# The first layer's mix split over two stages, with 14 weight sums taken earlier and 64 unread matmuls, in a two-layer recurrent network on eight cores

## The chip, the cores and the metric

One Trainium2 chip, all 8 NeuronCores. Each core takes one of the 8 sequences (2048 tokens, 1024 features) through both layers by itself, with its own copy of all weights; the cores exchange nothing. The metric is the device time of the slowest core, in microseconds (us); lower is better.

## The reference

```python
# layer 0
xn = layernorm(x)
xs = g*roll_half(xn) + (1-g)*xn          # the mix: token t with token t + 1024 (mod 2048)
xm = layernorm(xs)*ln_w + ln_b
k, v = xm @ key_w.T, xm @ value_w.T      # N = 64 each
s = scan(exp(-exp(tf)*k)*v, decay=exp(td)) @ output_w.T
h = gelu(xn @ ternary(W1).T + b1)        # W1: 4096 x 1024
x = x + s * silu(h @ ternary(W2).T + b2) # W2: 1024 x 4096
# layer 1
xn = layernorm(x)                        # bitlinear: int8-rounded activations, ternary weights
dt, b, c = softplus(bitlinear(xn, Wdt)), *split(bitlinear(xn, Wx))
y = prefix*cumsum(dt*b/prefix_shift)*tanh(c)
x = x + y * silu(xn @ ternary(weight).T)
# ternary(w): scale = mean(|w|), clip(round(w/scale), -1, 1)
```

Every ternary weight needs the mean of |w| over its whole matrix first: W1, W2 and the three matrices of layer 1 are each summed before the first of their blocks can be rounded.

## The kernel before, in words

The kernel is written by hand: each engine has its own program, ordered as written, and semaphores tie them together. Activations lie transposed (features on the partitions) in four groups of 512 tokens (`G = 4`), each of `DC = 8` chunks of 128 features. W1 and W2 are 32 blocks each (`J`), layer 1's matrices together 32 blocks of 128 x 1024.

1. **Norm.** 16 tiles of x come in. VectorE takes statistics (`stat`, `nmr`), ScalarE normalises (L914), TensorE transposes, VectorE evacuates (`evac`).
2. **Mix.** 32 steps n, four groups a of eight chunks. GpSimd makes the half product (`mix_a`, L1139), VectorE the mixed chunk `xs` (`mix_b`, L612), ScalarE its square `sqx` (L948), TensorE multiplies both (L405 to L407) into two PSUM banks that hold key, value, mean and mean square. `post(a, st)` in four parts on ScalarE and VectorE turns a group's banks into `states`; VectorE's last part is a scan (L657). Beside this, ScalarE takes 12 of the 16 sums of |W1| (`abs1`, L923) and VectorE four (`abs1d`, L662), as W1 (16 MB, resident) arrives. Then `scale` gives W1's scale.
3. **ffn1(0).** For each block p: ScalarE rounds (`tern1`, L955), VectorE clips to FP8 (`clip1`, L687), TensorE does 8 matmuls (L428), ScalarE the gelu (L968). VectorE also sums |W2| (`absw`, L698), whose 32 blocks pass through a ring of 11 staging slots.
4. **ffn1(1).** 32 blocks of TensorE on group 1, while ScalarE rounds W2 (`tern`, L961) and VectorE clips it (`clip`, L694). The last `KEEP = 11` blocks of W2 stay in the ring from the summing; the other 21 are loaded again.
5. **ffn2(0).** 8 passes of 32 matmuls (L442), each followed by silu (L989), the product with the attention output (L451, L714), and the residual sum (L716), which needs a tile of x (`xring`) loaded by SP's queue and a free slot of three. The 32 blocks of layer 1's weights are loaded and summed here, in turn by VectorE (L698) and ScalarE (L999).
6. **ffn2(1)** with the second norm of group 0 woven in (`ln2_at`) and layer 1's weights loaded again and rounded; then for groups in turn layer 1 (L465), ffn1(2), ffn2(2) and so on to the end.

All loads and stores of SP go through one queue in program order, and a load that waits for its slot holds up those behind it. `SLOT` gives the slot of every load, `free` the wait before it.

## Time and profile before

| | us |
|---|---|
| three timed runs | 961.73, 961.80, 963.93 |
| median | 961.8 |
| the profiled execution | 960.71 |
| its span, slowest core (core 6) | 958.0 |
| spans of the 8 cores | 948.5 to 958.0 |
| TensorE busy, of the span | 800.5 (84%) |
| VectorE busy | 675.7 (71%) |
| ScalarE busy | 629.6 (66%) |

The profiled execution is 1.1 us shorter than the median of the timed runs, and its span is 2.7 us shorter than its own time. All rows are those of core 6; times count from the start of its span. PE is TensorE's matmul side, PEld its weight loads, DVE VectorE, ACT ScalarE, POOL GpSimd, SPq the queue of SyncE.

### The profile page before, as it was taken

The numbers are of one execution on the slowest core, as the hardware profiler recorded it, in microseconds if no ns is written. First come the engines' busy times: TensorE is split into PE (matmuls) and PEld (weight loads), VectorE is DVE, ScalarE is ACT, GpSimd is POOL, SyncE is SP. The second block draws the span as 40 slices with busy tenths as digits, with TensorE's granted clock in tenths as the row PEclk, the third lists the DMA queues.
The fourth block names the chain that finished last, engine by engine and source line by source line (L and its number), as shares of the span: only waits on it lengthen the run. The fifth ranks groups of instructions, "written<-read, shape, count | busy, mean of one in ns | idle before, by whom it ended". The sixth has DMA issues, their size and how long they took to land.

```text
span 958.0 us, 11482 instructions; the slowest of 8 cores (948.5 to 958.0 us)
## 1 busy us (share of the span) xinstructions
PE 800.5 (84%) x3798; PEld 361.3 (38%) x3798; DVE 675.7 (71%) x1098; ACT 629.6 (66%) x780; POOL 107.2 (11%) x102
## 2 busy tenths in 40 slices
PE   1576579999997999999979999999999854777861
PEld 1521134444443444443434544444444422333320
DVE  4877789744435674778865548888453888899996
ACT  3479689899444784888865447877452555756563
POOL 0033200000000000111110001211100121222222
PEclk9955579999999999999989999999999967799896
DMA  8998159289897686431130231111012101111222
GB/s 238 350 347 292 54 151 327 100 241 292 243 302 247 190 210 202 122 66 34 22 67 12 67 99 23 13 21 23 12 56 67 34 11 21 13 22 23 24 24 31
DMA packets 34553, 112.38 MB, mean 117 GB/s; under 512 B 4224, under 2 KB 4480, under 8 KB 33216
## 3 DMA queue, kind: packets, MB, share of 16 engines
q1 hardware_dynamic: 29600, 101.17, 33.8%
q0 software_dynamic: 4896, 10.49, 8.6%
q8 instruction: 31, 0.51, 0.2%
q14 instruction: 26, 0.21, 0.1%
HBM read 93.82 MB, written 17.83 MB: 117 GB/s over the span
## 4 chain that ended last, share of the span: by engine, by line
PE 41%; ACT 20%; DVE 18%; issue 10%; DMA 8%; SPq 2%; POOL 0%; DVEq 0%; ACTq 0%; POOLq 0%
PE ps L442 15%; PE ps L428 11%; PE ps L465 10%; ACT stage L961 5%; DMA outT<-xring 4%; ACT hqb L968 3%; DVE l_all L729 2%; DVE l_all L753 2%; PE ps L492 2%; DMA xtile<-x 2%; DVE l_all L761 2%; DMA stage<-l1p 2%; DVE l_all L747 1%; DVE l_all L724 1%; ACT L1058 1%
## 5 line engine op out<-in xcount | busy, mean ns | idle before, releaser
L465 PE MATMUL ps<-xslot,l1q 128*128 128x512 bf16 x1024 | 244.4, 400 | 25.1 <-ACT l_all L1061 24.9
L428 PE MATMUL ps<-xslot,w1q 128*128 128x512 bf16 x1024 | 228.2, 384 | 11.4 <-ACT hqa L968 4.1
L442 PE MATMUL ps<-hqb,w2q 128*128 128x512 bf16 x768 | 179.4, 385 | 7.3 <-ACT hqb L968 7.3
L465 PEld LDWEIGHTS ps<-xslot,l1q 128*128 128x128 fp8e4 x1024 | 103.3, 102 | 159.8 <-issue 54.0
L428 PEld LDWEIGHTS ps<-xslot,w1q 128*128 128x128 fp8e4 x1024 | 100.5, 99 | 136.5 <-issue 20.1
L1143 POOL TENSOR_TENSOR l_all<-l_all 128x512 f32<-128x512 f32 x32 | 52.4, 1638 | 588.3 <-ACT l_all L1061 561.3
L442 PEld LDWEIGHTS ps<-hqb,w2q 128*128 128x128 fp8e4 x768 | 72.8, 99 | 91.7 <-issue 17.4
L961 ACT ACTIVATE stage<-stage,scl 128x1024 int32<-128x1024 f32 x64 | 71.9, 1137 | 0.9 <-DVE scl L847 0.9
L698 DVE TENSOR_REDUCE absc<-stage 128x1 f32<-128x1024 f32 x48 | 57.8, 1211 | 13.4 <-DMA stage<-l1p 13.4
L1055 ACT ACTIVATE l_all<-l_all 128x512 f32<-128x512 f32 x32 | 20.2, 630 | 67.8 <-DVE l_all L735 67.8
L989 ACT ACTIVATE sgate<-ps,vp 128x512 f32<-128x512 f32 x32 | 21.9, 684 | 62.5 <-PE ps L442 61.5
L968 ACT ACTIVATE hqb<-ps,vp 128x512 bf16<-128x512 f32 x96 | 60.8, 688 | 1.5 <-PE ps L428 1.2
L442 PE MATMUL ps<-hqa,w2q 128*128 128x512 bf16 x256 | 56.5, 379 | 0.0
L1052 ACT ACTIVATE l_all<-l_all 128x512 f32<-128x512 f32 x32 | 20.2, 630 | 48.9 <-DVE l_all L730 48.9
L694 DVE TENSOR_SCALAR w2q<-stage 128x1024 fp8e4<-128x1024 int32 x32 | 22.2, 694 | 35.2 <-ACT stage L961 35.2
L1148 POOL DMA_DIRECT2D outT<-l_all x32 | 28.1, 878 | 165.7 <-DVE l_all L765 165.7
L380 PE MATMUL ps<-identb,xtok 128*128 128x128 bf16 x128 | 15.5, 296 | 32.9 <-ACT xtok L914 32.2
L1058 ACT ACT_TABLE_LOAD x32 | 41.1, 1283 | 0.6
L714 DVE TENSOR_TENSOR sgate<-ps,sgate 128x512 f32<-128x512 f32 x32 | 21.9, 685 | 26.6 <-PE ps L451 25.8
L716 DVE TENSOR_TENSOR xring<-sgate,xring 128x512 f32<-128x512 f32 x32 | 22.1, 692 | 25.6 <-DMA xring<-xT 24.7
L1051 ACT ACT_TABLE_LOAD x31 | 39.8, 1283 | 0.6
L694 DVE TENSOR_SCALAR l1q<-stage 128x1024 fp8e4<-128x1024 int32 x32 | 21.9, 686 | 25.3 <-ACT stage L961 25.3
(147 smaller groups left out, 1188.3 us busy)
## 6 DMA issues: line engine op xcount, KB each, us to landing
stage<-l1p SPq DMA_DIRECT2D x58, 512.0 KB, 6.8
stage<-w2p SPq DMA_DIRECT2D x53, 512.0 KB, 10.4
w1f<-w1p SPq DMA_DIRECT2D x8, 2048.0 KB, 38.7
xtile<-x SPq DMA_DIRECT2D x16, 512.0 KB, 15.9
xring<-xT SPq DMA_DIRECT2D x32, 256.0 KB, 4.7
outT<-xring SPq DMA_DIRECT2D x32, 256.0 KB, 2.5
outT<-l_all POOLq DMA_DIRECT2D x32, 256.0 KB, 4.7
xnspill<-xslot POOLq DMA_DIRECT2D x1, 1024.0 KB, 5.9
```

The costliest lines, as they stand in the source:

```text
L428: m = e.matmul(bank(b), w1q[p][:, c * 128:(c + 1) * 128], X[g][:, c, :], start=(c == 0), stop=(c == DC - 1))
L442: m = e.matmul(bank(4 + c % 2), w2q[j][:, c * 128:(c + 1) * 128], hq(g)[j][:], start=(T == 0), stop=(T == J - 1))
L465: m = e.matmul(bank(w), l1q[4 * c + w][:, d * 128:(d + 1) * 128], src[:, d, :], start=(d == 0), stop=(d == DC - 1))
L694: e.tensor_scalar(dst[:], stg[SLOT[tern_src(T)]].bitcast(I32)[:], 1.0, -1.0, Alu.min, Alu.max, saturate=False)._wait_ge(s_tw, T + 1).then_ ...
L698: e.tensor_reduce(absc[:, col:col + 1], stg[SLOT[key]][:], AxX, Alu.add, apply_absolute_value=True)._wait_ge(s_S[SLOT[key]], CNT[key]).the ...
L716: e.tensor_add(xr[i % 3][:], sg[i % 2][:], xr[i % 3][:])._wait_ge(s_t, i + 1).then_inc(s_x1, 1)
L961: e.activation(stg[k].bitcast(I32)[:], stg[k][:], Act.Copy, scale=wrec[nm])._wait_ge(s_S[k], CNT[key]).then_inc(s_tw, 1)
L968: e.activation(hq(g)[p][:], bank(b), Act.Gelu, bias=b1v[:, p:p + 1])._wait_ge(s_f1, q + 1).then_inc(s_gelu, 1)
L1051: e.activation(L["z"], L["z"], Act.Exp, bias=bdt[:, s:s + 1])._wait_ge(s_z, k + 1).then_inc(s_ez, 1)
L1058: e.activation(cbuf[k % 2], cbuf[k % 2], Act.Tanh, bias=bx[:, 8 + s:9 + s])._wait_ge(s_ct, k + 1).then_inc(s_tanh, 1)
L1143: e.tensor_mul(L["gt"], L["h"], L["gt"])._wait_ge(s_gate, k + 1).then_inc(s_hg, 1)
L1148: e.dma_start(out=outT[c * 128:(c + 1) * 128, g * GW:(g + 1) * GW], in_=cbuf[k % 2], accum_op=Alu.add)._wait_ge(s_y, k + 1).then_inc(s_acc ...
```

## The change

- The mix runs in two places: groups 0 and 1 (16 steps) where it was, groups 2 and 3 (16 steps) inside ffn1(1), one step in each block from `MP = 8` on for VectorE and from block 10 to 25 for TensorE. There VectorE makes the square as well (`sq_b`, L638 of the new kernel). The tiles of `post` move from the region of stage slots 3 to 5 to that of slots 8 to 10.
- ScalarE's sums of |W1| begin inside the norm: four of the 12 there, one after each of the last four pairs of tiles.
- After each of the first 16 steps TensorE does four more matmuls of 128 x 512 into a bank that nobody reads.
- 14 of the 32 sums of layer 1's weights move from ffn2(0) to ffn1(1), all to VectorE, through slots 5 and 6; the other 18 are shared as before.
- `KEEP` falls from 11 to 8: 24 blocks of W2 are loaded again instead of 21, through five slots, and the ring in ffn1(0) has 8 slots.
- `SH` moves the second norm of group 0 two quarter passes later in ffn2(1). `setup_b` and its matmuls come one or two steps earlier in the norm, and ffn2(0) waits for the last states only at its third pass.

```diff
-        KEEP = 11
+        KEEP = 8
+        MP = 8
+        NB = 14
+        ABSP = [12 + (4 * i) // 3 for i in range(NB)]
+        EARLY = (6, 5) * 7
 ...
+        SH = (0, 2, 0, 0)
+        POSTP = {MP + 11: (2, 1), MP + 19: (3, 1)}
+        POSTQ = {MP + 10: (2, 0), MP + 11: (2, 2), MP + 18: (3, 0), MP + 19: (3, 2)}
 ...
             for T in range(KEEP, J):
                 load("t2", T, w2p, w2_block(T))
-            for i in range(9):
+                for i in range(NB):
+                    if ABSP[i] - 1 == T:
+                        load("a1", i, l1p, l1_block(i))
+            for i in range(NB, NB + 9):
                 load("a1", i, l1p, l1_block(i))
+            e.wait_ge(s_kvm, 32)
+            e.wait_ge(s_absd, NB)
 ...
-            for n in range(32):
 ...
+            for n in range(2 * DC):
+                kv(n)
+                for k in range(4):
+                    e.matmul(bank(6 if n < DC else 3), identb[:], X[0][:, k, :], start=True, stop=True)
 ...
             for p in range(J):
                 ffn1(1, p)
-            e.wait_ge(s_dp, 4 * G)
-            e.wait_ge(s_stb, G)
-            e.wait_ge(s_ow, 1)
+                if MP + 2 <= p < MP + 2 + 2 * DC:
+                    kv(2 * DC + p - MP - 2)
+            e.wait_ge(s_dp, 4 * 3)
 ...
-            for T in range(J):
-                clip(T)
+            for p in range(J):
+                if p in POSTP:
+                    post(*POSTP[p])
+                if MP <= p < MP + 2 * DC:
+                    mix_b(2 * DC + p - MP)
+                    sq_b(2 * DC + p - MP)
+                if p >= 2:
+                    clip(p - 2)
+                if p in POSTQ:
+                    post(*POSTQ[p])
+                if p in ABSP:
+                    i = ABSP.index(p)
+                    absw(l1_col(l1_block(i)), ("a1", i), s_absd)
+            clip(30)
+            clip(31)
 ...
+            for q in range(8):
+                norm1(q)
+                if q >= 4:
+                    abs1(q - 4)
+            for n in range(2 * DC):
+                sq(n)
+                if n in (8, 10, 12, 14):
+                    post(0, (n - DC) // 2)
+                if n % 2 and n < 15:
+                    abs1(4 + n // 2)
+            post(1, 0)
+            abs1(11)
+            post(1, 1)
 ...
             tern1(0)
             tern1(1)
+            post(1, 2)
             for p in range(J):
                 if p + 2 < J:
                     tern1(p + 2)
-                if p < 3:
-                    post(G - 1, p + 1)
+                if p == 1:
+                    post(1, 3)
                 gelu(0, p)
             for p in range(J):
                 gelu(1, p)
-                if p == 0:
+                if p == MP + 10:
+                    post(2, 0)
+                if p == MP + 18:
+                    post(3, 0)
 ...
+                if p == 2:
                     e.wait_ge(s_scd, 2)
-                tern(p)
+                if p >= 2:
+                    tern(p - 2)
 ...
+            tern(30)
+            tern(31)
+            e.wait_ge(s_kvm, 32)
```

On TensorE, at the end of the mix, the order was (`xs` and `sqx` are the two buffers of the mixed chunk and its square, `kvp` and `oned` their weights, `scl` the sums for the scale):

```order
L405 MATMUL ps<-xs_260,kvp 128x512
L406 MATMUL ps<-xs_260,oned 64x512
L407 MATMUL ps<-sqx_264,oned 64x512
L410 MATMUL ps<-scl,onesf 128x1
L428 MATMUL ps<-xslot_204,w1q_44 128x512 x8
```

and is now:

```order
L399 MATMUL ps<-xs_260,kvp 128x512
L400 MATMUL ps<-xs_260,oned 64x512
L401 MATMUL ps<-sqx_264,oned 64x512
L425 MATMUL ps<-xslot_204,identb 128x512 x4
L428 MATMUL ps<-scl,onesf 128x1
L446 MATMUL ps<-xslot_204,w1q_44 128x512 x8
```

The four matmuls of L425 stand behind every step, also behind the last, ahead of the scale.

On ScalarE, at the start of ffn1(0), the last group's `post` stood between roundings and gelus:

```order
L932 ACTIVATE at_msq<-ps 64x512
L955 ACTIVATE w1f<-w1f,scl 128x1024 x3
L934 ACTIVATE at_rs<-at_rs,sm 64x512
L935 ACTIVATE at_rs<-at_rs 64x512
L968 ACTIVATE hqa_76<-ps,vp 128x512
L955 ACTIVATE w1f<-w1f,scl 128x1024
L937 ACTIVATE at_kr<-at_kr,sm 64x512
L968 ACTIVATE hqa_77<-ps,vp 128x512
```

Now it is group 1's, and its three logarithms and exponentials all stand before the first gelu:

```order
L977 ACTIVATE at_rs<-at_rs,sm 64x512
L978 ACTIVATE at_rs<-at_rs 64x512
L999 ACTIVATE w1f<-w1f,scl 128x1024 x2
L980 ACTIVATE at_kr<-at_kr,sm 64x512
L999 ACTIVATE w1f<-w1f,scl 128x1024
L1012 ACTIVATE hqa_76<-ps,vp 128x512
```

On VectorE, in ffn1(1), clips of W2 followed each other:

```order
L694 TENSOR_SCALAR w2q_142<-stage_217 128x1024
L694 TENSOR_SCALAR w2q_143<-stage_218 128x1024
L694 TENSOR_SCALAR w2q_144<-stage_208 128x1024
L694 TENSOR_SCALAR w2q_145<-stage_209 128x1024
L694 TENSOR_SCALAR w2q_146<-stage_210 128x1024
```

The same place now, in the blocks with a step of the mix, some of them with a sum of layer 1's weights (L723) as well:

```order
L634 SCALAR_TENSOR_TENSOR xs_259<-xslot_206,sm,mixt_261 128x512
L638 TENSOR_TENSOR sqx_263<-xs_259 128x512
L719 TENSOR_SCALAR w2q_142<-stage_210 128x1024
L723 TENSOR_REDUCE absc<-stage_214 128x1
L634 SCALAR_TENSOR_TENSOR xs_260<-xslot_206,sm,mixt_262 128x512
L638 TENSOR_TENSOR sqx_264<-xs_260 128x512
L719 TENSOR_SCALAR w2q_143<-stage_211 128x1024
L723 TENSOR_REDUCE absc<-stage_213 128x1
```

A clip of W2 now stands behind a mix, a square and, in 14 of the blocks, ahead of a sum.

## Rows read from the trace of the kernel before

**Rows 1.** Windows: stretch, busy of PE, PEld, DVE, ACT, POOL, clock, DMA, GB/s.

```profile
75.00:100.00 25.00, 16.70 (x38) 3.53 (x36) 20.59 (x23) 21.20 (x32) 9.23 (x12) 0.50 0.71 238
...
150.00:175.00 25.00, 25.00 (x117) 11.35 (x116) 25.00 (x30) 24.95 (x31) 0.00 (x0) 1.00 0.93 313
275.00:300.00 25.00, 23.70 (x107) 9.98 (x105) 8.51 (x10) 9.38 (x17) 0.00 (x0) 1.00 1.00 319
```

**Rows 2.** Timeline, norm and mix; columns: start, us, engine, line, operation.

```profile
48.42 2.37 ACT L914 ACTIVATE xtok<-xtile,rs 128x1024 bf16<-128x1024 f32 x2 [2.78 <-DVE rs L584]
...
53.90 1.13 ACT L948 ACTIVATE sqx<-xs 128x512 bf16<-128x512 bf16 x2
...
57.19 0.61 PE L405 MATMUL ps<-xs,kvp 128*128 128x512 bf16 x1
...
57.72 0.64 PE L406 MATMUL ps<-xs,oned 128*64 128x512 bf16 x1
```

**Rows 3.** Groups by line, 0 to 210 us: count, busy, mean ns, idle before.

```profile
L698 DVE TENSOR_REDUCE absc<-stage 128x1 f32<-128x1024 f32 x32 | 38.7, 1209 | 0.0
...
L612 DVE SCALAR_TENSOR_TENSOR xs<-xslot,sm,mixt 128x512 bf16<-128x512 bf16 x32 | 26.8, 843 | 9.0 <-PE ps L407 8.3 <-POOL mixt L1139 0.6
...
L948 ACT ACTIVATE sqx<-xs 128x512 bf16<-128x512 bf16 x32 | 18.8, 618 | 11.4 <-DVE xs L612 11.4
...
L657 DVE TENSOR_TENSOR_SCAN at_st<-sm,at_kv 64x512 f32<-64x512 f32 x4 | 5.6, 1406 | 0.3
...
L648 DVE TENSOR_TENSOR at_vr<-ps,at_rs 64x512 f32<-64x512 f32 x4 | 2.8, 693 | 0.1
```

**Rows 4.** Timeline of ACT in the mix: two sums, four apart.

```profile
86.56 1.90 ACT L923 ACTIVATE absdump<-w1f 128x2048 bf16<-128x2048 f32 x1
...
103.26 1.90 ACT L923 ACTIVATE absdump<-w1f 128x2048 bf16<-128x2048 f32 x1
```

**Rows 5.** Timeline, end of the mix and start of ffn1(0).

```profile
117.90 0.16 DVE L678 RECIPROCAL scl<-scl 128x1 f32<-128x1 f32 x1
...
120.18 5.16 PE L428 MATMUL ps<-xslot,w1q 128*128 128x512 bf16 x16 [2.51 <-DVE w1q L687]
...
127.84 1.28 ACT L968 ACT_TABLE_LOAD   x1
...
132.00 5.20 PE L428 MATMUL ps<-xslot,w1q 128*128 128x512 bf16 x12 [4.14 <-ACT hqa L968]
```

**Rows 6.** Windows around the start of ffn1(0), columns as in Rows 1.

```profile
122.00:124.00 2.00, 2.00 (x8) 0.75 (x6) 1.76 (x3) 1.94 (x3) 0.00 (x0) 0.66 0.40 156
130.00:132.00 2.00, 0.00 (x0) 0.03 (x1) 2.00 (x4) 2.00 (x4) 0.00 (x0) 0.54 0.00 0
```

**Rows 7.** Chain of waits: a warm run of 32 matmuls (start, us, what).

```profile
570.03 6.91 PE ps L428 x32
```

**Rows 8.** Timeline, start of ffn1(1).

```profile
184.66 7.71 PE L428 MATMUL ps<-xslot,w1q 128*128 128x512 bf16 x35
...
187.18 1.14 ACT L961 ACTIVATE stage<-stage,scl 128x1024 int32<-128x1024 f32 x1
```

**Rows 9.** Timeline of PE, ffn2(0) and ffn2(1).

```profile
239.91 13.98 PE L442 MATMUL ps<-hqa,w2q 128*128 128x512 bf16 x64
253.82 0.39 PE L451 MATMUL ps<-states,owb 64*128 64x512 bf16 x1
254.14 7.08 PE L442 MATMUL ps<-hqa,w2q 128*128 128x512 bf16 x32
...
304.15 0.52 PE L451 MATMUL ps<-states,owb 64*128 64x512 bf16 x1 [3.21 <-ACT sgate L989]
304.59 5.12 PE L442 MATMUL ps<-hqb,w2q 128*128 128x512 bf16 x16
...
327.41 0.61 PE L492 MATMUL ps<-identb,xn1tok_a 128*128 128x128 bf16 x8 [1.53 <-ACT xn1tok_a L1027]
```

**Rows 10.** Timeline of DVE in ffn2(0).

```profile
288.05 0.69 DVE L716 TENSOR_TENSOR xring<-sgate,xring 128x512 f32<-128x512 f32 x1 [10.27 <-DMA xring<-xT]
```

More of the change, by code:

```diff
@@ L240, in act_abs @@
         def act_abs(i):
-            return i % 2 == 1
+            return i >= NB and i % 2 == 1
         def n_abs(i, act):
@@ L330, in _ @@
                 load("t2", T, w2p, w2_block(T))
-            for i in range(9):
+                for i in range(NB):
+                    if ABSP[i] - 1 == T:
+                        load("a1", i, l1p, l1_block(i))
+            for i in range(NB, NB + 9):
                 load("a1", i, l1p, l1_block(i))
+            e.wait_ge(s_kvm, 32)
+            e.wait_ge(s_absd, NB)
             for i in range(3):
@@ L335, in _ @@
             for s in range(DC):
-                for i in range(9 + 4 * s, min(32, 13 + 4 * s)):
+                for i in range(NB + 9 + 3 * s, min(32, NB + 12 + 3 * s)):
                     load("a1", i, l1p, l1_block(i))
@@ L374, in _, with kv @@
             e.wait_ge(s_const, 80)
+            def kv(n):
+                a, c = n // DC, n % DC
+                kb = 4 + 2 * (a % 2)
+                if c == 0:
+                    if a >= 2:
+                        e.wait_ge(s_dp, 4 * (a - 1))
+                    else:
+                        e.wait_ge(s_d0, 2)
+                st, sp = c == 0, c == DC - 1
+                e.wait_ge(s_xs, n + 1)
+                e.matmul(bank(kb), kvp[:, c * 128:(c + 1) * 128], xs[n % 2][:], start=st, stop=sp)
+                e.matmul(bank(kb + 1)[0:N, :], oned[:], xs[n % 2][:], start=st, stop=sp)
+                e.matmul(bank(kb + 1)[N:128, :], oned[:], sqx[n % 2][:], start=st, stop=sp)._wait_ge(s_sq, n + 1).then_inc(s_kvm, 1)
             for n in range(16):
@@ L663, in abs1d @@
                     s_w1in[i // 2], 16).then_inc(s_ab1d, 1)
-            for n in range(2, 32):
-                a, c = n // DC, n % DC
-                mix_b(n)
-                if a and c in (1, 3, 5):
-                    post(a - 1, (c - 1) // 2)
-                if n in (6, 14, 22, 30):
-                    abs1d(n // 8)
+            for q in range(8):
+                stat(2 * q)
+                if q:
+                    nmr(q - 1)
+                stat(2 * q + 1)
+                if q >= 2:
+                    evac(2 * q - 4)
+                    evac(2 * q - 3)
+                if q == 4:
+                    setup_a()
+                    e.tensor_copy(owb[:], owf[:])._wait_ge(s_owin, 16).then_inc(s_ow, 1)
+                if q == 5:
+                    setup_b()
+            nmr(7)
+            mix_b(0)
+            evac(12)
+            mix_b(1)
+            evac(13)
+            evac(14)
+            evac(15)
+            for n in range(2, 2 * DC):
+                mix_b(n)
+                if n in (9, 11, 13):
+                    post(0, (n - 9) // 2)
+                if n in (3, 7, 12):
+                    abs1d((n - 3) // 4)
+            post(1, 0)
+            abs1d(3)
+            post(1, 1)
             def scale(n, k, src, numel, eps, op1):
@@ L901, in _, with norm1 @@
             e.activation(etf, tfv, Act.Exp).then_inc(s_a0, 1)
-            for q in range(8):
+            def norm1(q):
                 kk = 2 * (q % 2)
@@ L939, in post @@
                     e.activation(states[:, a * GW:(a + 1) * GW], AT["st"][:], Act.Copy)._wait_ge(s_dp, 4 * a + 4).then_inc(s_stb, 1)
[L941 to L952 removed]
+            for q in range(8):
+                norm1(q)
[7 more added lines that the diff above has]
+                    abs1(4 + n // 2)
+            post(1, 0)
+            abs1(11)
+            post(1, 1)
             def tern1(p):
@@ L972, in _ @@
             tern1(1)
+            post(1, 2)
             for p in range(J):
@@ L1066, in _ @@
             for c in range(DC):
-                for i in range(4 * c, 4 * c + 2):
+                for i in range(NB + 3 * c, min(32, NB + 3 * c + 1)):
                     if act_abs(i):
@@ L1073, in _ @@
                     cast(0, c - 3)
-                for i in range(4 * c + 2, 4 * c + 4):
+                for i in range(NB + 3 * c + 1, min(32, NB + 3 * c + 3)):
                     if act_abs(i):
```

116 lines of the change are left out of this document (47 added, 69 removed).

## The prediction

> **What bounds the kernel now.** I read the busy shares by slice first, then windows, then the groups of lines, the timeline of each seam, and the chain of waits. From 150 us on TensorE is close to full; the first 130 us are not its time. In the mix (75 to 100 us) ScalarE is busy 21.20 of 25 us and VectorE 20.59, TensorE runs at 0.50 of its full clock (1.2 of 2.4 GHz), and the DMA share has already dropped to 0.71 because W1 has landed [rows 1]. So W1's scale waits for ScalarE's and VectorE's work, not for data. Four sums of |W1| and eight mix steps take 103.26 - 86.56 = 16.7 us [rows 4], 2.09 us a step, and half of the 32 steps have nothing to do with W1's scale or with ffn1(0). In ffn1(0) and ffn1(1) a block needs 1.73 us on each of three engines: TensorE eight matmuls at 6.91/32 = 0.216 us [rows 7], VectorE and ScalarE likewise full in ffn1(0) (25.00 and 24.95 of 25) [rows 1]. ffn1(1) leaves VectorE mostly free. In ffn2(0) TensorE is stopped by transfers: DMA share 1.00 at 319 GB/s [rows 1], VectorE 10.27 us idle for one tile of x [rows 10], and at the end TensorE idle for 3.21 us and slow after it [rows 9].
>
> **The change, part by part.** The sum is made on the profiled execution, 960.7 us, which is 1.1 us under the median of 961.8.
>
> *Norm, later by 5.8.* Four sums of 1.90 (2.0 with the read of the accumulator) follow the last four pairs of tiles on ScalarE. It has gaps of 2.78 us there [rows 2], so the first sum fits. With it a pair costs ScalarE about 0.5 + 2.37 + 2.0 us and 0.5 for the hand-over of the factors, 5.4 against 4.7 that VectorE needs; over the last pairs that adds 3.7, and the last sum stands ahead of the first square, 2.1. The first square moves from 53.90 [rows 2] to 59.7. `setup_b` and the cast of the output weights only change places.
>
> *First mix to scale.* Eight steps with `post` cost 16.7 [rows 4]; the first eight have no `post` (3.3 of ScalarE), 13.4. I add 1.5 for a cold start. Then come the mean square 0.6, the twelfth sum 2.0, logarithm and exponential 1.3, VectorE's two products 1.4 [rows 3], the scale 1.3. Together 59.7 + 13.4 + 1.5 + 16.7 + 6.6 = 97.9, where 117.90 stood [rows 5]. The first matmul of ffn1(0) follows 2.28 later, as now: 100.2 instead of 120.18. **-20.0.**
>
> *The unread matmuls.* Warm, a step of the mix costs TensorE twice 0.32 (from one product of 64 rows to the next start, 253.82 to 254.14 [rows 9], the nearest row) and four times 0.216: 1.5 us under 2.09, hidden behind ScalarE. Cold, 0.53 + 0.57 for the step [rows 2], four times 0.43 (12 in 5.20 [rows 5]) and 0.13 for the change of weights, 2.95: longer than 2.09, so TensorE would be the bound. While it is cold it is without a pause, which is how it was each time the clock rose: ffn1(0) started cold at 120.18 and was at full clock within the window 122 to 124 (0.66) [rows 5, 6]. So I expect two or three cold steps, the 1.5 above, then a warm clock into ffn1(0). If the clock were warm anyway, they cost nothing.
>
> *ffn1(0).* Now 64.5 us (120.18 to 184.66 [rows 5, 8]) for 32 x 1.73 = 55.3. The 9.2 more are the `post` of group 3 among the gelus, with table loads of 1.28 [rows 5], 4.14 us of idle TensorE, and two cold starts (clock 0.54 after the idle time [rows 6]). Afterwards all exponentials stand ahead of the first gelu, one load is left, but between the first and second clip VectorE still does `kv`, a copy and a scan (0.74 + 0.14 + 1.41 [rows 3]), waits about 1.2 for ScalarE, and does one sum of |W2|, 1.2. TensorE idles 3.7 us; 1.3 for a clock that may fall. 60.3. **-4.2.** The ring of 8 slots is not short: a block of 0.5 MB takes 1.6 us at 313 GB/s [rows 1], a turn of the ring 13.8.
>
> *ffn1(1) and the first pass of ffn2(0).* Now 184.66 to 246.9 (half of 13.98 after 239.91 [rows 8, 9]), 62.2 us. Afterwards, from ffn1(1)'s start: VectorE follows ScalarE's roundings up to the clip of block 5, at 8 x 1.73 + 0.6 + 1.14 + 0.7 = 16.3. Then 16 steps of a mix, a square and a clip. A mix is 0.84 as it stands beside GpSimd's [rows 3], 0.76 queued. A clip is 0.6: a clip and a sum of |W| fill VectorE in 1.73 [rows 1], and the sum is 1.21, 1.13 queued [rows 3]. The square on VectorE has no row. Its upper bound is the float product of the same length, 0.69 [rows 3], its lower one half of that, 0.35; I take 0.6 as the nearest row is the product. That is 1.97 x 16 = 31.5, less the last clip 0.6, plus nine sums 10.2, plus `post` of group 2 (three products, 0.74, 0.14, scan: 4.3), plus 0.8 waiting for its logarithm. TensorE's last product follows 0.6 later: 63.1. The end is ScalarE's: six gelus queued 3.4, eight roundings at 1.14 [rows 8] 9.1, `post` of group 3 3.3, two table loads 2.6, 1.7 until its block is there, the last clip 0.7: 20.9. The first pass of ffn2(0) takes its weights as they are clipped and ends with them, at 84.0. **+21.8.** By engine alone it would be less: ScalarE 55.3 + 11.8 = 67.1, TensorE 55.3 + 16 x 0.64 + 6.9 = 72.4. These are the lower bound; the upper one is lock-step, below. TensorE's own 10 us for the products thus lie beside the waits.
>
> By the Trainium skill's page VectorE: DVE Perf Modes, section The perf-mode tier table, `tensor_tensor` on 16-bit operands runs at twice the rate of 32-bit ones; the square would then be about 0.4 (an estimate from the page), and the result about 3 us lower. No row here shows such a product.
>
> *ffn2(0), passes 2 to 8.* Now 246.9 to 304.59 [rows 9], 57.7. 18 blocks of layer 1 pass there instead of some 26 and the tiles of x come ahead of nine fewer; 7 x (6.91 + 0.32) + 1.2 for the last hand-overs = 51.8. **-5.9.** The third-pass wait for the last states is not felt: group 3's scan ends before the first pass does. *ffn2(1):* the idle 3.21 ahead of it goes and with it the cold start, 16 matmuls in 5.12 instead of 3.45 [rows 9, 7]: **-1.7**; the second norm comes two quarter passes later, so the wait of 1.53 for it [rows 9] goes: **-1.5**. Its last piece, the row of scales, still stands four quarter passes ahead of layer 1. The spill of group 3 on GpSimd's queue moves from 116 to some 225 us, nobody waits. After that nothing changes, and no gain is lost, since each stage there starts when TensorE's previous one ends.
>
> Sum: -20.0 - 4.2 + 21.8 - 5.9 - 1.7 - 1.5 = -11.5. 960.7 - 11.5 = 949.2, and 1.1 to the median: **950.3 us**.
>
> **The rivals.**
>
> *Lock-step in ffn1(1).* VectorE's mix n waits for TensorE's product n-2, TensorE's blocks for gelus, ScalarE's `post` for VectorE and GpSimd's half product for the mix before it. If each of 16 steps pays one more hand-over of 0.5, it is +8: 958. For it: before, the mix never reached its engines' own rates (VectorE 20.59 of 25 [rows 1]). Against: three banks and two steps' lead. Part of this is in my 84.0.
>
> *SP's queue.* The 24 loads of W2 now turn in five slots and stand behind the sums' loads, each of which waits for the sum two before it. In blocks with no sum (15, 19, 23) the load of the next has to wait a block longer. A block of W2 late by 3 us twice: 956. The DMA rate speaks against it: 38 blocks of 0.5 MB at 313 GB/s [rows 1] are 64 us of 77.
>
> *The cold mix, the one on the other side.* If the clock stays at 0.50 through the first mix, the 16 steps cost 16 x 2.95 = 47.2 on TensorE instead of 31.6, and ffn1(0) starts cold (1.3): 950.3 + 16.9 = 967. It decides once a step is over 2.09. For it: the mix ran at 0.50 from 50 us on although TensorE counted as busy for 16.70 of 25 us [rows 1]. Against: the pauses of that mix vanish while TensorE is the bound. The Trainium skill's page TensorE: Matmul & The Clock Gate, section A second HAM failure mode: psum-queue depth-cycling, describes a stream of N=512 matmuls in groups whose small pauses make the clock go up and down; by that rule part of this loss would come even if the clock rises once.
>
> *Absorbed.* If ffn1(1) grows by all that the opening gains, the change is the rest, about -1: 961. And *better*: a square at 0.35 and a norm that hides its sums give 943.
>
> **How the numbers follow.** Forecast 0.50 (its own range 943 to 957), lock-step 0.17, queue 0.08, cold 0.10, absorbed 0.07, better 0.08. A measurement tells about 0.3%, 2.9 us. Faster takes the forecast, the better case and nearly all of the first two rivals, 0.81; within 0.3% absorbed and a part of lock-step, 0.09; slower the cold mix, 0.10. The range leaves out the cold mix and the far end of the better case: 940 to 961.
>
> **What would show it.** First square near 60 us; clock 1.0 from about 67 us; first matmul of ffn1(0) near 100 and of ffn1(1) near 161; TensorE waiting for VectorE's square from block 18 on; first pass of ffn2(0) ending near 244; first of ffn2(1) near 295. A clock of 0.50 beyond 75 us, a start of ffn1(0) after 110, or idle time ended by a load of W2 would show a rival right. A first pass that ends after 252 makes the prediction wrong.

## The result, and the profile after

The changed kernel takes 965.6 us (median of 11 runs, 962.0 to 983.6) where the one before takes 961.7 in the same comparison: a ratio of 1.0043, 95% interval 1.0030 to 1.0056. That is slower by 0.4%. The prediction was 950.3, faster, with a range up to 961: wrong in sign and outside the range. (In some executions the cores of one die ran at a lower clock and the time was some per cent longer: such runs count in the medians and extremes here and below, and not in the ratios.) The profiled execution is 965.3 us long (slowest core 5, span 963.7).

The opening does what was forecast. Granted clock (PEclk) and DMA share by stretches, where [rows 1] stood:

```profile
core 5: us, PE busy (x) PEld busy (x) DVE busy (x) ACT busy (x) POOL busy (x), PEclk, DMA share, GB/s
60.00:65.00 5.00, 4.68 (x12) 1.13 (x12) 1.62 (x3) 3.66 (x7) 0.69 (x1) 0.50 1.02 354
65.00:70.00 5.00, 5.00 (x24) 1.79 (x23) 4.23 (x5) 4.46 (x6) 2.46 (x3) 0.97 1.00 334
70.00:80.00 10.00, 9.97 (x44) 3.31 (x43) 7.38 (x8) 9.46 (x15) 4.49 (x6) 1.00 0.99 342
80.00:90.00 10.00, 7.94 (x31) 2.47 (x28) 8.45 (x9) 7.99 (x12) 1.75 (x2) 1.00 0.89 291
...
160.00:190.00 30.00, 30.00 (x140) 12.60 (x139) 19.40 (x29) 24.58 (x30) 9.89 (x9) 1.00 0.55 161
190.00:230.00 40.00, 33.28 (x139) 12.33 (x137) 31.57 (x44) 24.92 (x30) 10.87 (x9) 0.91 0.85 261
230.00:250.00 20.00, 9.63 (x38) 3.80 (x37) 12.50 (x16) 15.25 (x18) 0.00 (x0) 0.83 0.93 287
```

TensorE's clock is at 0.50 (1.2 GHz) in a stretch in which it is busy for 4.68 of 5 us, and at 0.97 and then 1.00 (2.4 GHz) in the next ones; ffn1(0) begins at 99.17 us where it was 120.18 [rows 5]. From 190 us on TensorE loses time, 6.7 of 40 us and then 10.4 of 20, while the DMA share is 0.85 and 0.93. Its pauses between 190 and 265 us, with what ended each:

```profile
core 5 of [0, 1, 2, 3, 4, 5, 6, 7], span 963.7 us
start us, us, engine line op out<-in xcount [idle before <-releaser]
200.38 0.38 PE L399 MATMUL ps<-xs,kvp 128*128 128x512 bf16 x1 [1.70 <-DVE xs L634]
...
210.02 0.58 PE L399 MATMUL ps<-xs,kvp 128*128 128x512 bf16 x1 [4.09 <-DVE xs L634]
...
232.06 1.89 PE L446 MATMUL ps<-xslot,w1q 128*128 128x512 bf16 x8 [1.24 <-ACT hqb L1012]
243.07 3.39 PE L446 MATMUL ps<-xslot,w1q 128*128 128x512 bf16 x8 [9.13 <-ACT hqb L1012]
263.37 0.58 PE L469 MATMUL ps<-states,owb 64*128 64x512 bf16 x1 [3.09 <-ACT sgate L1054]
263.88 8.42 PE L460 MATMUL ps<-hqa,w2q 128*128 128x512 bf16 x32
...
272.56 7.08 PE L460 MATMUL ps<-hqa,w2q 128*128 128x512 bf16 x32
```

Each of these pauses names an engine. Behind the two largest stand loads in whole or in part: of the 4.09 us at 210.02, VectorE spends 1.59 waiting for the load of an early sum, and the rest in that sum and in `post(2, ·)`. Follow the 9.13 us back. Block 31 wants the bank of gelu 28, which ScalarE gives at 242.24; ahead of it ScalarE stands in `post(3, ·)`, and there waits for VectorE, 2.02 and 2.47 us:

```profile
235.23 0.72 ACT L977 ACTIVATE at_rs<-at_rs,sm 64x512 f32<-64x512 f32 x1 [2.02 <-DVE at_rs L646]
...
240.12 0.81 ACT L980 ACTIVATE at_kr<-at_kr,sm 64x512 f32<-64x512 f32 x1 [2.47 <-DVE at_kr L650]
240.95 1.28 ACT L1012 ACT_TABLE_LOAD   x1
242.24 0.69 ACT L1012 ACTIVATE hqb<-ps,vp 128x512 bf16<-128x512 f32 x1
```

VectorE in turn stands in two early sums whose load has not landed, 3.39 and 2.95 us, just ahead of the two pieces of `post` that ScalarE asks for:

```profile
232.77 1.22 DVE L723 TENSOR_REDUCE absc<-stage 128x1 f32<-128x1024 f32 x1 [3.39 <-DMA stage<-l1p]
...
234.51 0.68 DVE L646 TENSOR_TENSOR at_rs<-ps,at_msq 64x512 f32<-64x512 f32 x1
...
238.15 1.22 DVE L723 TENSOR_REDUCE absc<-stage 128x1 f32<-128x1024 f32 x1 [2.95 <-DMA stage<-l1p]
239.40 0.68 DVE L650 TENSOR_TENSOR at_kr<-ps,at_rs 64x512 f32<-64x512 f32 x1
```

In ffn1(1) as a whole (158 to 247 us) the waits for loads, with their number and the longest, are on this core (on cores 0 and 3 they are about 8 to 9 and 3 to 4 us):

```profile
DVE absc L723 <- DMA stage<-l1p: 12.0, 7, 3.4
...
ACT stage L1005 <- DMA stage<-w2p: 9.1, 4, 3.5
```

After that a second kind shows: the third pass of ffn2(0) waits 3.09 us for ScalarE's evacuation of the first one (`sgate`, L1054), which stands behind two sums of |W| that wait for their own loads:

```profile
255.97 1.06 ACT L1064 ACTIVATE absdump<-stage 128x1024 bf16<-128x1024 f32 x1 [4.57 <-DMA stage<-l1p]
...
260.08 1.06 ACT L1064 ACTIVATE absdump<-stage 128x1024 bf16<-128x1024 f32 x1 [2.96 <-DMA stage<-l1p]
...
261.25 1.28 ACT L1054 ACT_TABLE_LOAD   x1
262.54 0.69 ACT L1054 ACTIVATE sgate<-ps,vp 128x512 f32<-128x512 f32 x1
```

The slowest core exaggerates (at the end of this stretch it is some 5 us later than the median core), so the experiments are read from landmarks of ScalarE's timeline, each the median over the eight cores of the profiled execution: the first and the last gelu of ffn1(1), the first evacuation of ffn2(0) ("evac 0"), the first of ffn2(1) ("evac 1"). Each landmark is from one execution: the change and its repetition e13 differ by 0.8 us in evac 0 and by less in the others. Time is the median of the runs, the ratio is to the kernel before in the same comparison.

| kernel | first gelu | last gelu | between | evac 0 | evac 1 | time | ratio, 95% interval |
|---|---|---|---|---|---|---|---|
| before | 185.6 | 239.1 | 53.5 | 248.9 | 311.2 | 961.7 | |
| the change | 159.8 | 242.6 | 82.8 | 257.8 | 312.1 | 965.6 | 1.0043 (1.0030 to 1.0056) |
| e1_split_only | 159.5 | 231.8 | 72.3 | 250.4 | 315.8 | 968.3 | 1.0060 (1.0044 to 1.0076) |
| e2_no_dummies | 158.6 | 241.8 | 83.2 | 256.6 | 310.5 | 961.9 | 0.9992 (0.9976 to 1.0008) |
| e3_no_early_loads | 159.6 | 234.4 | 74.8 | 249.8 | 305.8 | 956.1 | 0.9940 (0.9919 to 0.9961) |
| e4_before_dummies | 186.6 | 240.1 | 53.5 | 250.8 | 312.6 | 963.4 | 1.0013 (0.9998 to 1.0028) |
| e5_silu_first | 160.2 | 242.4 | 82.2 | 249.2 | 308.5 | 961.2 | 0.9993 (0.9977 to 1.0009) |
| e6_queue_place | 160.4 | 245.2 | 84.8 | 261.4 | 316.7 | 966.1 | 1.0051 (1.0038 to 1.0063) |
| e7_eight_early | 159.8 | 232.4 | 72.6 | 247.0 | 307.2 | 957.9 | 0.9963 (0.9951 to 0.9975) |
| e8_post3_last | 160.9 | 244.0 | 83.1 | 261.3 | 314.7 | 964.3 | 1.0037 (1.0022 to 1.0051) |
| e9_combined | 158.9 | 232.2 | 73.3 | 237.8 | 297.7 | 951.4 | 0.9897 (0.9877 to 0.9916) |
| e10_ten_early | 157.5 | 236.8 | 79.3 | 243.0 | 302.4 | 952.3 | 0.9894 (0.9875 to 0.9913) |
| e11_combined_dummies | 159.7 | 233.1 | 73.4 | 238.7 | 299.5 | 950.8 | 0.9884 (0.9864 to 0.9904) |
| e12_before_silu_first | 186.1 | 239.6 | 53.5 | 246.5 | 312.9 | 963.4 | 1.0019 (1.0006 to 1.0033) |
| e13_change_again | 159.7 | 242.6 | 82.9 | 258.6 | 312.8 | 965.4 | 1.0051 (1.0032 to 1.0071) |
| e14_no_dummies_again | 158.2 | 242.3 | 84.1 | 257.2 | 311.4 | 964.7 | 1.0035 (1.0017 to 1.0053) |
| e15_combined_no_early | 157.8 | 230.0 | 72.2 | 235.5 | 315.8 | 969.6 | 1.0091 (1.0075 to 1.0107) |
| e16_half_loads | 160.3 | 239.3 | 79.0 | 255.3 | 309.6 | 962.0 | 1.0001 (0.9986 to 1.0016) |

So the change is 25.8 us ahead at ffn1(1), 3.5 behind at its last gelu, 8.9 behind at evac 0 and 0.9 behind at evac 1.

### The profile page after: what moved, and what is told of

It reads as the page before. It is cut to its first block, busy times and chain, and to the rows that moved or that the text cites. A ratio compares the mean times of both kernels' runs of the same rounds, so it can differ in the third digit from the quotient of the medians.

```text
span 963.7 us, 11596 instructions; the slowest of 8 cores (949.1 to 963.7 us)
## 1 busy us (share of the span) xinstructions
PE 803.9 (83%) x3862; PEld 365.2 (38%) x3862; DVE 688.7 (71%) x1121; ACT 615.9 (64%) x752; POOL 114.4 (12%) x102
## 4 chain that ended last, share of the span: by engine, by line
PE 45%; DVE 19%; ACT 14%; issue 11%; DMA 8%; SPq 2%; POOL 0%; DVEq 0%; ACTq 0%; POOLq 0%
PE ps L460 19%; PE ps L446 11%; PE ps L483 10%; DMA stage<-l1p 4%; ACT stage L1005 3%; DMA w1f<-w1p 3%; DVE l_all L767 2%; DVE l_all L791 2%; PE ps L510 2%; DVE l_all L799 2%; SPq L277 1%; DVE l_all L785 1%; DVE l_all L762 1%; ACT L1123 1%; DVE l_all L763 1%
## 5 line engine op out<-in xcount | busy, mean ns | idle before, releaser
L483 PE MATMUL ps<-xslot,l1q 128*128 128x512 bf16 x1024 | 245.2, 401 | 25.2 <-ACT l_all L1126 25.0
L446 PE MATMUL ps<-xslot,w1q 128*128 128x512 bf16 x1024 | 232.3, 385 | 17.7 <-ACT hqb L1012 13.8
L460 PE MATMUL ps<-hqb,w2q 128*128 128x512 bf16 x768 | 176.8, 382 | 7.3 <-ACT hqb L1012 7.3
L483 PEld LDWEIGHTS ps<-xslot,l1q 128*128 128x128 fp8e4 x1024 | 103.6, 102 | 160.4 <-issue 54.9
L446 PEld LDWEIGHTS ps<-xslot,w1q 128*128 128x128 fp8e4 x1024 | 98.4, 99 | 144.3 <-issue 37.7
L723 DVE TENSOR_REDUCE absc<-stage 128x1 f32<-128x1024 f32 x55 | 66.3, 1209 | 19.8 <-DMA stage<-l1p 19.8
L1054 ACT ACTIVATE sgate<-ps,vp 128x512 f32<-128x512 f32 x32 | 21.9, 686 | 88.6 <-PE ps L460 88.5
L1206 POOL TENSOR_SCALAR mixt<-xslot,sm 128x512 f32<-128x512 bf16 x32 | 32.1, 1007 | 185.6 <-DVE w2q L719 86.7
L999 ACT ACTIVATE w1f<-w1f,scl 128x1024 int32<-128x1024 f32 x32 | 36.3, 1138 | 2.7 <-DVE scl L703 2.7
```

What stands on the lines that cost most here:

```text
L446: m = e.matmul(bank(b), w1q[p][:, c * 128:(c + 1) * 128], X[g][:, c, :], start=(c == 0), stop=(c == DC - 1))
L460: m = e.matmul(bank(4 + c % 2), w2q[j][:, c * 128:(c + 1) * 128], hq(g)[j][:], start=(T == 0), stop=(T == J - 1))
L483: m = e.matmul(bank(w), l1q[4 * c + w][:, d * 128:(d + 1) * 128], src[:, d, :], start=(d == 0), stop=(d == DC - 1))
L723: e.tensor_reduce(absc[:, col:col + 1], stg[SLOT[key]][:], AxX, Alu.add, apply_absolute_value=True)._wait_ge(s_S[SLOT[key]], CNT[key]).the ...
L999: e.activation(w1f[p].bitcast(I32), w1f[p], Act.Copy, scale=wrec["w1"]).then_inc(s_tw1, 1)
L1206: e.tensor_scalar(mixt[n % 2][:], X[(a + 2) % G][:, c, :], gsig[:, c:c + 1], 1.0, Alu.mult, Alu.mult).then_inc(s_mt, 1)
```

## The experiments

**Early sums away** (e1_split_only). `NB = 0`, the passes of ffn2(0) take four sums each:

```diff
-        NB = 14
+        NB = 0
...
-                for i in range(NB + 3 * c, min(32, NB + 3 * c + 3)):
+                for i in range(NB + 4 * c, min(32, NB + 4 * c + 4)):
```

> The changed kernel without the 14 early sums: all 32 sums of layer 1's weights stand in the eight passes of ffn2(0) again, four in a pass, split between VectorE and ScalarE; the split mix and the dummy matmuls stay. Theory L (the early sums and their loads starve VectorE and ScalarE in ffn1(1), where they add 14 blocks of 512 KB to W2's): ffn1(1) and the first pass of ffn2(0), 95.2 us now, fall to 80 to 86, no idle time of TensorE over 2 us ahead of block 31, passes 2 to 8 take 57 to 60; total 951 to 957. Rival H (the hand-overs of post(2) and post(3) between ScalarE and VectorE hold the gelus whatever the loads do): ffn1(1) and that pass stay at 90 or more, the 9.13 us of block 31 stays above 5, total 962 to 967.

Theory L is right on ffn1(1), which is 10.5 us shorter, and wrong on the total, which is higher, above both ranges: from evac 0 to evac 1 it takes 65.4 us instead of 54.3. What early sums cost in ffn1(1), the passes give back, and more. Rival H falls with the idle time of block 31, which shrinks from 9.13 to 2.49 us although `post(3, ·)` stands where it did.

**The further matmuls away** (e2_no_dummies).

```diff
-                for k in range(4):
-                    e.matmul(bank(6 if n < DC else 3), identb[:], X[0][:, k, :], start=True, stop=True)
```

> The changed kernel without the four further matmuls in each chunk of the first mix. If the step of the mix is set by the round of VectorE, ScalarE and TensorE and three cold matmuls (3 x 0.43 us) still fit beside the 1.52 us step: the scale matmul comes at 96 to 100 us instead of 96.08, total 965 to 969. Rival (the warm clock shortens every step by the halved matmuls of the chain): steps of 1.9 to 2.1 us, scale matmul at 102 to 106, total 972 to 976.

The total is lower than either expectation, and the landmarks say why it need not be higher: the first gelu of ffn1(1) comes 1.2 us earlier, although the clock is at half in most of the mix. The slowest core of this run is warm up to 70 us; the other seven stand at 0.50 from 60 to 90 us:

```profile
core 7: us, PE busy (x) PEld busy (x) DVE busy (x) ACT busy (x) POOL busy (x), PEclk, DMA share, GB/s
60.00:65.00 5.00, 3.49 (x12) 0.95 (x11) 3.91 (x4) 5.00 (x9) 1.72 (x2) 0.91 0.99 338
65.00:70.00 5.00, 2.71 (x9) 0.82 (x9) 4.07 (x6) 5.00 (x8) 3.31 (x4) 1.00 1.01 341
70.00:80.00 10.00, 7.37 (x17) 1.61 (x16) 7.06 (x10) 8.63 (x13) 4.04 (x6) 0.56 1.00 346
80.00:90.00 10.00, 4.89 (x12) 1.06 (x11) 7.34 (x8) 8.63 (x12) 1.51 (x2) 0.50 0.82 270
```

So the three cold matmuls of a step hold nobody up. The 4 us between this run and the change are looked at again below.

**Early sums without their loads** (e3_no_early_loads). VectorE sums part of `X[0]` instead, so 14 sums of layer 1's weights are missing (a wait for VectorE moves further down SP's queue):

```diff
-                for i in range(NB):
-                    if ABSP[i] - 1 == T:
-                        load("a1", i, l1p, l1_block(i))
...
-                    absw(l1_col(l1_block(i)), ("a1", i), s_absd)
+                    absn(l1_col(l1_block(i)), EARLY[i], s_absd)
```

> The changed kernel with the 14 early sums kept on VectorE, each over a buffer of the same size that is already there (part of slot 0 of x), and their 14 loads left out of SP's queue: so 14 of the 32 sums of layer 1's weights are not computed here. Theory L: the work of VectorE alone does not hold TensorE; ffn1(1) and the first pass 82 to 87 us, VectorE's waits for a load gone in ffn1(1), idle time ahead of block 31 under 4 us; total 952 to 957. Rival V (VectorE's added 14 x 1.2 us and the posts behind it are the bound): 91 to 95 us as now, total 961 to 965.

ffn1(1) is 8.0 of the 10.5 us shorter. So 14 more sums on VectorE cost 2.5 us, and their loads 8.0. "Loads" is two things here, for without them SP's queue also no longer waits for the slots of the early sums. ffn1(1) and the first pass of ffn2(0) together take 81.7 us on this run's slowest core (from 157.92 us to the end of 32 matmuls of the pass), just under the 82 to 87 of theory L:

```profile
231.89 6.85 PE L456 MATMUL ps<-hqa,w2q 128*128 128x512 bf16 x31
239.36 7.28 PE L456 MATMUL ps<-hqa,w2q 128*128 128x512 bf16 x33 [0.62 <-DVE w2q L715]
```

**The kernel before with the further matmuls** (e4_before_dummies). The same two lines in its mix.

> The kernel before with the four further matmuls in each of the 32 chunks of its mix. There a chunk takes 2.09 us by ScalarE, so the matmuls have room whether warm or cold. Expected: the same time within 0.3% (959 to 963), with the granted clock at 1.0 from some 15 us into the mix, worth at most the 2 us of ffn1(0)'s first block. Rival: the faster clock shortens the chunk as well, 4 us or more off the total.

The interval takes in no change, and the first gelu of ffn1(1) is 1.0 us later. The clock is at 1.00 from 60 to 118 us on the slowest core, where the kernel before had 0.50 (75 to 100 us, [rows 1]): no gain from it.

**The evacuation ahead of the sums** (e5_silu_first). ScalarE's sums of a pass go one pass later:

```diff
-                for i in range(NB + 3 * c, min(32, NB + 3 * c + 1)):
-                    if act_abs(i):
-                        absa(i)
                 if c >= 1:
                     silu(0, c - 1)
...
-                for i in range(NB + 3 * c + 1, min(32, NB + 3 * c + 3)):
+                for i in range(NB + 3 * c - 3, min(32, NB + 3 * c)) if c else ():
```

> The changed kernel with ScalarE's sums of layer 1's weights in ffn2(0) moved one pass later, behind the sigmoid-weighted evacuation (L1054) of the pass before, which they stood ahead of. Theory S (that evacuation stands behind sums that wait for their loads, so the third pass of TensorE starts late and cold): the evacuation of the first pass comes under 2 us after the pass ends instead of some 9, TensorE's idle 3.09 us ahead of the third pass and its cold pass go, ffn2(1) starts 3 to 5 us earlier against the end of ffn1(1); total 960 to 963. Rival (the passes are bound by the DMA engines in any case): the idle time only moves to a later pass, total 964 to 967.

Theory S holds: evac 0 comes 6.8 us after the last gelu instead of 15.2, evac 1 3.6 us earlier, time 4.4 lower.

**Queue order** (e6_queue_place). Each early load one place later:

```diff
-                if ABSP[i] - 1 == T:
+                if ABSP[i] == T:
```

> The changed kernel with each of the 14 early loads one place later in SP's queue, behind the next load of W2, so that W2's load does not stand behind a wait for VectorE's sum. Theory Q (the queue's order holds W2's loads): ScalarE's 9.1 us of waits for a W2 load go, ffn1(1) 4 us or more shorter, total 958 to 962. Theory B (the DMA engines are full: 34 blocks of 512 KB at some 1.75 us each are 59 us, in 20 steps of 2.4 us): the waits move from W2's loads to the sums' loads, ffn1(1) within 2 us of now, total 963 to 967.

Theory Q, that W2's loads are held by their place, falls. In the profiled run ScalarE no longer waits for a load of W2 in ffn1(1), and VectorE's waits stay:

```profile
DVE absc L723 <- DMA stage<-l1p: 11.5, 5, 3.6
```

ffn1(1) is no shorter (84.8). This moves each early load by one place only: the queue still waits 29.3 us in all for slots of early sums (44.2 in the change).

**Eight early sums** (e7_eight_early). `NB = 8`, `ABSP = (12, 14, 16, 18, 21, 23, 25, 28)`.

> The changed kernel with 8 early sums, spread over blocks 12 to 28, and 24 in the passes of ffn2(0), three in each. Theory B (bytes in a stretch): without early sums ffn1(1) took 72 us from its first gelu to its last and the passes to ffn2(1)'s first end 65, with 14 it is 83 and 54; 8 of them leave 28 blocks = 49 us for 48 us of steps, so ffn1(1) 74 to 77 and the passes 56 to 60, total 957 to 962. Rival (any early sum costs in proportion, 0.75 us each): ffn1(1) 78 to 79, total 965 to 968 between the two kernels measured.

It is not in proportion, and cheaper than theory B had it: with 8 sums ffn1(1) is as short as with none (72.6 and 72.3), and the passes take 60.2. This alone makes the change a gain, 0.37%.

**`post(3, ·)` last** (e8_post3_last). It goes behind the last gelu, rounding and clip.

> The changed kernel with post(3), the four steps of the last quarter's states, behind the last gelu, rounding and clip of ffn1(1) instead of at blocks 26 to 28. Theory P (post(3) with its two table loads stands ahead of gelu 28 and holds block 31): TensorE's idle 9.13 us ahead of block 31 falls below 3, the last gelu comes 5 us or more earlier, but the first evacuation of ffn2(0) and the loads into the three slots that post(3) frees come some 5 us later, total 961 to 965. Rival (the loads hold W2's roundings and VectorE just as long): block 31's idle time shrinks, the first pass ends no earlier, total 965 to 970.

The landmarks speak for the rival, though the total, 964.3, lies in the range of theory P: the idle time of block 31 shrinks to 3.33 us on the profiled core, the last gelu comes 1.4 us later than in the change, and TensorE waits in the first pass instead, for clips of W2 whose loads are late. The place of `post` only chose where the lateness showed:

```profile
233.75 1.89 PE L446 MATMUL ps<-xslot,w1q 128*128 128x512 bf16 x8 [3.33 <-ACT hqb L1014]
244.94 0.38 PE L460 MATMUL ps<-hqa,w2q 128*128 128x512 bf16 x1 [3.25 <-DVE w2q L719]
247.73 0.58 PE L460 MATMUL ps<-hqa,w2q 128*128 128x512 bf16 x1 [2.42 <-DVE w2q L719]
```

**The parts together** (e9_combined). `NB = 8`, sums behind the evacuation, no further matmuls, and in ffn2(0) the transfers of x ahead of layer 1's loads:

```diff
-        KEPT = (10, 0, 1, 2, 8, 9)
-        NB = 14
+        KEPT = (0, 1, 2, 8, 9, 10)
+        NB = 8
...
-                for i in range(NB + 9 + 3 * s, min(32, NB + 12 + 3 * s)):
-                    load("a1", i, l1p, l1_block(i))
                 if s >= 2:
                     xstore(s - 2)
                 if s >= 3:
                     xload(s)
+                for i in range(NB + 9 + 3 * s, min(32, NB + 12 + 3 * s)):
+                    load("a1", i, l1p, l1_block(i))
```

> Three changes to the changed kernel together: 8 early sums at blocks 12 to 28, ScalarE's sums of ffn2(0) one pass later (behind the evacuation of the pass before; the last pass takes what is left), and no further matmuls in the mix; with them the order of slots of the last six loads and of SP's queue in ffn2(0) (transfers of x ahead of layer 1's loads), so that no load waits for a sum that stands behind it. If the parts add up (8 early sums 7.7 us under the changed kernel's 965.6, the moved sums 4.4, no further matmuls 3.7, all against the common runs): 948 to 953. If they share their gain, because after the first pass the DMA engines bound the passes: 955 to 958, as with 8 early sums alone.

951.4 us, 1.0% under before. That it hits the range for parts that add up is in part luck: 3.7 us of that sum were the further matmuls, which are worth less (below), and the order of x's transfers changed along with the three parts and was not tried by itself. The first evacuation waits for nothing but its table, and the passes take 59.9 us, 1.3 us over TensorE's own time (eight passes of 7.33 us from one product with the states to the next):

```profile
233.56 3.67 ACT L1003 ACTIVATE stage<-stage,scl 128x1024 int32<-128x1024 f32 x3 [0.54 <-DMA stage<-w2p]
237.25 1.28 ACT L1052 ACT_TABLE_LOAD   x1
238.54 0.69 ACT L1052 ACTIVATE sgate<-ps,vp 128x512 f32<-128x512 f32 x1
240.17 1.06 ACT L1062 ACTIVATE absdump<-stage 128x1024 bf16<-128x1024 f32 x1 [0.94 <-DMA stage<-l1p]
```

**Ten early sums** in that kernel (e10_ten_early), `NB = 10`.

> The combined kernel with 10 early sums instead of 8, at every 1.8 blocks. Theory B: ffn1(1) then holds 30 blocks = 52 us for 48 us of steps from block 11 on, so it is 2 to 4 us longer than with 8, and the passes up to 3 us shorter; total within 3 us of the combined kernel.

ffn1(1) is 6.0 us longer, more than expected; the passes do not shorten (59.4), since TensorE bounds them already. The time is the same within the intervals, though evac 1 is 4.7 us later in the profiled execution (956.2 us, above the median of 952.3). Why so little of that reaches the end of the slowest core in the other runs is open.

**The further matmuls** in that kernel (e11_combined_dummies), and the change again with and without them on one chip (e13_change_again, e14_no_dummies_again):

> The combined kernel with the further matmuls kept. If they cost what the changed kernel without them showed (scale matmul 1.1 us earlier without them, total 3.8 us less): 3 to 5 us over the combined kernel. If that was only how the cores fell out: within 1.5 us of it.

> The changed kernel itself once more, so that it and the kernel without the further matmuls share one chip and one set of runs. Expected 964 to 967.

> The changed kernel without the further matmuls of the mix, once more, beside the change itself. If they cost what the two separate comparisons said: 3 to 5 us under it. If they cost only the 1 us that the scale matmul comes later with them, as the combined kernels with and without them say: within 1.5 us of it, 963 to 966.

With and without they overlap in both pairs (0.9884 and 0.9897; 1.0051 and 1.0035). The 4 us of the first comparison did not come again. What does come again, in all three pairs, is the delay: with the further matmuls the first gelu of ffn1(1) is 0.8 to 1.5 us later, and evac 1 1.4 to 1.8. In the combined kernel the time does not show it.

**The kernel before with the evacuation first** (e12_before_silu_first).

> The kernel before with ScalarE's sums in ffn2(0) one pass later, behind the evacuation (the last pass takes what is left). Its passes 2 to 8 wait for loads (288 to 301 GB/s from 247 us on), so theory B expects that the earlier evacuation only lets TensorE wait later: 959 to 963, the same within 0.3%. Theory S alone (the evacuation's place is worth what it saves TensorE): 3.2 us of idle time and a cold pass less, 956 to 958.

Evac 0 is 2.4 us earlier, evac 1 is 1.7 us later, and the time is 0.2% higher. The wait only moves, to the transfers of x behind layer 1's loads (VectorE), and from there to TensorE, which idles 2.54 and 5.47 us for evacuations:

```profile
287.86 0.69 DVE L716 TENSOR_TENSOR xring<-sgate,xring 128x512 f32<-128x512 f32 x1 [11.57 <-DMA xring<-xT]
```

```profile
299.68 0.37 PE L451 MATMUL ps<-states,owb 64*128 64x512 bf16 x1 [2.54 <-ACT sgate L989]
305.52 0.58 PE L451 MATMUL ps<-states,owb 64*128 64x512 bf16 x1 [5.47 <-ACT sgate L989]
```

**The combined kernel without early sums** (e15_combined_no_early).

> The combined kernel (evacuations ahead of the sums, no further matmuls, x's transfers ahead of layer 1's loads) without early sums: all 32 in the passes, four in each. Theory B (32 blocks of 1.75 us and eight transfers of x are 63 us and can start only near 236 us): ffn1(1) as short as with 8 early sums, the first evacuation near 238 us, but ffn2(1)'s first end at 308 to 315 instead of 297.7; total 961 to 968. Rival (early sums only cost; the place of the evacuations was all): as the combined kernel or better, 947 to 952.

Evac 0 is the earliest of all, and evac 1 is 18 us later than in the combined kernel. It lies at 315.8, as in e1_split_only, whose evac 0 came 15 us later: with all 32 sums in the passes their end does not follow their start. From 240 to 280 us its DMA engines never rest, and TensorE then works 7.71 of 20 us:

```profile
core 4: us, PE busy (x) PEld busy (x) DVE busy (x) ACT busy (x) POOL busy (x), PEclk, DMA share, GB/s
...
230.00:240.00 10.00, 10.00 (x48) 4.51 (x47) 4.00 (x5) 5.73 (x7) 0.00 (x0) 1.00 0.76 195
240.00:260.00 20.00, 20.00 (x92) 8.52 (x90) 7.54 (x8) 7.52 (x13) 0.00 (x0) 1.00 0.99 309
260.00:280.00 20.00, 19.48 (x89) 8.26 (x87) 7.91 (x9) 7.93 (x14) 0.00 (x0) 1.00 1.00 265
280.00:300.00 20.00, 7.71 (x34) 3.24 (x34) 7.27 (x8) 6.78 (x12) 0.00 (x0) 0.86 0.77 230
```

**Half the bytes of the early loads** (e16_half_loads).

```diff
-                        load("a1", i, l1p, l1_block(i))
+                        load("a1", i, l1p, l1_block(i), 512)
```

> The changed kernel with each of the 14 early loads cut to half its bytes, in the same places of SP's queue with the same waits; VectorE sums the half that came and as many values of x's slot 0, so its work is the same: half of those 14 blocks' sums is not computed here. Theory B (bytes): 14 x 0.87 = 12 us less for the DMA engines, so ffn1(1), first gelu to last, falls from 83 to 75 to 78. Theory Q (the queue's waits, or the number of loads): 81 or more.

79.0 us: above the range of theory B and below that of theory Q. The loads at full size cost 8.0 us, at half size and in the same places 4.2 (79.0 against 74.8 without loads). So bytes count: the queue waits nearly as long as before. But they are not all. These 14 half loads move the bytes of 7 whole ones, and 8 whole ones in the kernel of e7 left ffn1(1) at 72.6. What differs is how long SP's queue stands before an early load until VectorE has done the sum two before it, the one that used the slot (158 to 247 us, each on its slowest core; in order: the change, 8 early sums, 10, 14 half loads):

```profile
SPq L314 <- DVE absc L723: 44.2, 12, 7.3
SPq L314 <- DVE absc L723: 2.2, 3, 0.7
SPq L314 <- DVE absc L721: 20.5, 8, 8.5
SPq L314 <- DVE absc L730: 39.3, 12, 7.9
```

Nor are the DMA engines full all the while: in the change their share is 0.71 to 0.83 on the eight cores from 200 to 220 us, and 0.98 to 1.00 only from 220 to 240. So late loads are the cause of the 8.0 us, and both their bytes and the turn of the two slots go with it; how it divides between the two is open, as no run changed the slots or the spacing alone. That half of the bytes would fit nearly without cost was wrong.

## Why the prediction was wrong

*Opening.* First square at 60.12 us (59.7 forecast), full clock from 65 to 70 (67), ffn1(0) from 99.17 (100.2), ffn1(1) from about 158 (160.5). The two terms, -20.0 and -4.2, together 24.2, came out as 26.6 on the profiled core and 25.8 in the medians. Right. That the further matmuls were needed for it was not: without them the mix ran at 0.50 on seven cores, on the eighth at 0.50 to 0.56 from 70 us, and ended no later. The cold rival priced its cold step with those matmuls in it, and they are what would have made it long.

*The step that failed* is "ffn1(1) and the first pass of ffn2(0)", priced at 84.0 from the engines' own work. It took 95.2 on the profiled core (158.07 to 253.3) and about 91 in the median of the cores. The engines' sum was fair: without the loads the same work, sums of VectorE included, took 81.7. The square on VectorE took 0.42 us (priced 0.6). By the Trainium skill's page VectorE: DVE Perf Modes, section The perf-mode tier table, a `tensor_tensor` on bf16 runs at twice the rate of its fp32 form, which gives an estimate of about 0.4; the trace agrees, but it did not matter. TensorE's step with a product took 2.385 us, as priced (1.73 + 0.64). What was missing is the loads, a term put at nothing. They were dismissed under the rival on SP's queue: 38 blocks of 0.5 MB at 313 GB/s are 64 us of 77. That averages over the whole of ffn1(1), and the early ones cannot start before their slots are free, near block 11 (the first goes out at 175.36 us on the profiled core). From there 20 blocks of W2 and 14 of layer 1 are 34 x 524,288 bytes, 56 us at the 319 GB/s of [rows 1], in 20 steps of 2.385 = 48: 8 us too much, which is also what taking the loads out gave. With 8 early sums it is 28 blocks, 46 us in 48: no cost, measured 0.3.

This second sum was made afterwards, and two other runs do not bear it out. With 10 early sums it gives 1 us, measured 7.0 over none (79.3 and 72.3); with 14 half loads, 27 blocks' bytes, it gives none, measured 4.2. So its 8 us are in part luck. Early loads also wait their turn in SP's queue, for one of two slots, 2.2 us in all with 8 of them and 20.5 with 10; that this is what the sum lacks is argued, not shown.

*Passes 2 to 8*, priced at 51.8, took 56.9 on that core (253.3 to 310.25). Late loads held ScalarE's sums, and these held the evacuation that TensorE's third pass needs: of the 5.1 us too much, 3.09 are this wait and 1.3 the pass behind it, 8.42 us at a clock of 0.83 where a later one takes 7.08. Changing only that order gave 3.6 us at evac 1. That fewer sums relieve the passes was right: with all 32 in them they take 11.1 us longer than in the change, and 20.4 longer in the combined kernel. The kernel before was near two limits there: DMA engines at 1.00 and TensorE busy for 23.70 of 25 us ([rows 1]), 62.3 us between the evacuations for 58.6 of TensorE's own. There, moving the evacuations ahead gained nothing (e12).

*ffn2(1).* The cold start went, as forecast (16 matmuls in 3.63 us instead of 5.12). The wait for the second norm did not: 0.95 and 0.21 us of idle time stand there, where 1.53 was to go.

*The lock-step rival* (958) had the right place, and neither the size nor the mechanism. The *queue* rival (956) came nearest to the mechanism: loads that wait for the sum two before them, and W2 late, for which ScalarE waited 9.1 us on the profiled core. It had the size too small and left out that the sums' own loads would be late, for which VectorE waited 12.0. *Absorbed* named the right outcome, ffn1(1) growing by all that the opening gains, with no cause. The mark set in advance, a first pass that ends after 252, was passed on the slowest core, with 253.3, and on one other.

*Why slower and not equal.* At evac 1 the change is only 0.9 us behind in the medians, and its median span 1.3 (954.1 and 952.8). The measured 3.9 is that of the slowest core: the spans go from 949.1 to 963.7 in the change and from 948.5 to 958.0 before. The slowest core is 5.4 us behind the median at evac 1 and takes 4.6 us more for the rest. In the repetition the median span is 956.6, so one execution does not fix how much of the loss all cores share. Why the cores are hit unequally was not tested.

*Where 26 us went*, in the medians, by differences between runs: the second mix and its `post` in ffn1(1), with three more blocks of W2 to load, 18.8 (72.3 against 53.5), VectorE's part of 14 sums 2.5, their loads 8.0, the way to evac 0 5.4 more (15.2 against 9.8); given back in the passes 8.0.
